# Cross-attention over 32 batches: the SBUF buffers are allocated in another sequence, so that both operands of every projection start at the same place modulo 512 bytes

### What does this kernel compute?

```python
def layernorm(x, gamma, beta):
    mu = jnp.mean(x, axis=-1, keepdims=True)
    var = jnp.mean((x - mu) ** 2, axis=-1, keepdims=True)
    return gamma * (x - mu) * jax.lax.rsqrt(var + EPS) + beta
# state (32, 512, 512), context (32, 77, 512), 16 heads of 64, all float32
xs = layernorm(state, ln_gamma, ln_beta)
xc = layernorm(context, ln_gamma, ln_beta)
q = split_heads(xs @ Wq + bq)        # Wq, Wk, Wv: (512, 1024)
k = split_heads(xc @ Wk + bk)
v = split_heads(xc @ Wv + bv)
scores = jnp.einsum('bhqd,bhkd->bhqk', q, k) * scale
attn = jax.nn.softmax(scores, axis=-1)
o = jnp.einsum('bhqk,bhkd->bhqd', attn, v)
o = o.transpose(0, 2, 1, 3).reshape(B, S, N_HEADS * D_ATT)
return o @ Wo + bo + state           # Wo: (1024, 512)
```

### What does the change do?

The large buffers of `whole` are allocated ahead of the small ones, `k_in` gets 84 instead of 77 elements per pair, and in the second stage `o_s` and `k_s` change their places in the sequence. The instructions, their order and their shapes are as before; the accesses to `k_in` name its first 77 elements per pair.

```diff
+    KEY_PITCH = 84
...
         wq_s = sb(whole, "wq_s", [P, 2, DC, H], F32R)
         wo_s = sb(whole, "wo_s", [P, 2, PAIRS, D], F32R)
         ident = sb(whole, "ident", [P, P])
+        x_in = sb(whole, "x_in", [P, QT, D])
+        x_n = sb(whole, "x_n", [P, QT, D])
+        x_s = sb(whole, "x_s", [P, 2, DC, S], F32R)
+        k_in = sb(whole, "k_in", [P, PAIRS, KEY_PITCH])
         gam = sb(whole, "gam", [P, DC])
         bet = sb(whole, "bet", [P, DC])
         bq_c = sb(whole, "bq_c", [P, PAIRS])
         minus_half = sb(whole, "minus_half", [P, 4])
         eps_c = sb(whole, "eps_c", [P, 4])
-        x_in = sb(whole, "x_in", [P, QT, D])
-        x_n = sb(whole, "x_n", [P, QT, D])
-        x_s = sb(whole, "x_s", [P, 2, DC, S], F32R)
-        k_in = sb(whole, "k_in", [P, PAIRS, KEYS])
         x_stats = sb(whole, "x_stats", [P, QT, 6])
         x_counts = sb(whole, "x_counts", [P, 1])
         x_mv = sb(whole, "x_mv", [P, QT, 2])
...
-    sp.dma_start(g["k_in"][:, :, :], g["k_dram"]...)
+    sp.dma_start(g["k_in"][:, :, 0:g["KEYS"]], g["k_dram"]...)
...
         x_bo = sb(st, "x_bo", [P, QT, D])
+        o_s = sb(st, "o_s", [P, 2, PAIRS, S], F32R)
         q_s = sb(st, "q_s", [P, 2, S])
-        k_s = sb(st, "k_s", [P, PAIRS, W2])
         v_r = sb(st, "v_r", [P, KB, PAIRS, 2, DH])
         prob = sb(st, "prob", [P, 2, QT, 2, KP])
         pT_s = sb(st, "pT_s", [P, PAIRS, QT, 2, KP])
-        o_s = sb(st, "o_s", [P, 2, PAIRS, S], F32R)
         o_out = sb(st, "o_out", [P, 2, D])
         bo_b = sb(st, "bo_b", [P, D])
+        k_s = sb(st, "k_s", [P, PAIRS, W2])
         neg_max = sb(st, "neg_max", [P, 2, QT, 2])
...
-                    nc.vector.tensor_copy(k_s[rows, pairs, cols], k_in[rows, pairs]).then_inc(keys_ready, 1)
+                    nc.vector.tensor_copy(k_s[rows, pairs, cols], k_in[rows, pairs, 0:KEYS]).then_inc(keys_ready, 1)
```

More of the change, by code:

```diff
@@ L119, in load_keys @@
 def load_keys(sp, g, key):
-    sp.dma_start(g["k_in"][:, :, :], g["k_dram"][:, :, bass.ds(key, g["KEYS"])].rearrange("m p c -> p m c")).then_inc(g["k_loaded"], 16)
+    sp.dma_start(g["k_in"][:, :, 0:g["KEYS"]], g["k_dram"][:, :, bass.ds(key, g["KEYS"])].rearrange("m p c -> p m c")).then_inc(g["k_loaded"], 16)
 def x_statistics(nc, dve, g, b, tiles):
```

### What does the profiler show before the change?

One profiled execution on the slowest core, in us unless ns is written; L12 is line 12 of the kernel. 1 busy time (PEld: TensorE's weight loads), 2 busy tenths in 40 slices (PEclk: granted clock), 3 DMA queues, 4 the chain that ended last, 5 costly groups with the idle time before them and its releaser, 6 DMA issues.

```text
span 2208.8 us, 58659 instructions
## 1 busy us (share of the span) xinstructions
PE 2154.6 (98%) x21536; PEld 1801.7 (82%) x21536; DVE 1283.2 (58%) x2727; ACT 1031.4 (47%) x4735; POOL 685.1 (31%) x793
## 2 busy tenths in 40 slices
PE   6999879999999999999999999999999999999998
PEld 5888668888888888888888888888888888888886
DVE  7333365566566666656666665666666566666642
ACT  3222154545545454554445455454545544454551
POOL 2000133333333333333333333333333333333331
PEclk9999989999999999999999999999999999999999
DMA  7333323433444334334334334443343343343421
GB/s 250 113 113 126 106 71 83 101 88 97 100 105 105 94 97 99 96 90 105 93 87 105 88 97 100 105 105 94 97 99 96 91 105 90 90 105 89 97 58 53
DMA packets 187221, 219.61 MB, mean 99 GB/s; under 512 B 51633, under 2 KB 115121, under 8 KB 187185
## 3 DMA queue, kind: packets, MB, share of 16 engines
q1 hardware_dynamic: 178544, 198.13, 35.6%
q10 hardware_dynamic: 8640, 20.98, 2.4%
HBM read 132.00 MB, written 54.53 MB: 84 GB/s over the span
## 4 chain that ended last, share of the span: by engine, by line
PE 85%; DVE 1%; SPq 0%; issue 0%; ACT 0%; DMA 0%; POOL 0%; DVEq 0%; ACTq 0%; POOLq 0%
PE bank L38 22%; PE bank L40 21%; PE bank L39 21%; PE bank L955 12%; PE bank L975 9%; SPq L651 0%; ACT prob L894 0%; DMA x_in<-in_x 0%; DVE o_s L800 0%; DVE x_stats L128 0%; POOL prob L717 0%; DVE x_in L756 0%; DMA x_n<-x_in 0%; POOL x_rstd L146 0%; DVE neg_max L778 0%
## 5 line engine op out<-in xcount | busy, mean ns | idle before, releaser
L717 POOL TENSOR_TENSOR prob<-prob,recip 128x308 f32<-128x308 f32 x512 | 385.1, 762 | 1169.3 <-DVE recip L793 1169.3
L894 ACT ACTIVATE prob<-bank,neg_max 128x77 f32<-128x77 f32 x2048 | 635.6, 336 | 193.6 <-DVE neg_max L778 193.5
L881 ACT ACTIVATE q_s<-bank,bq_c 128x512 f32<-128x512 f32 x256 | 176.4, 689 | 745.1 <-PE bank L40 716.5
L778 DVE TENSOR_REDUCE neg_max<-bank 128x4 f32<-128x308 f32 x512 | 238.9, 478 | 349.6 <-PE bank L955 341.4
L894 ACT ACTIVATION_READ_ACCUMULATOR prob<-bank,neg_max 128x1 f32 x2048 | 440.1, 215 | 0.0
L38 PE MATMUL bank<-wo_s,o_s 128*128 128x512 f32 x1024 | 424.8, 415 | 1.4 <-DVE o_s L800 1.4
L38 PE MATMUL bank<-x_s,wq_s 128*128 128x512 f32 x1024 | 414.4, 405 | 6.9 <-POOL x_s L167 6.6
L40 PE MATMUL bank<-x_s,wq_s 128*128 128x512 f32 x1024 | 406.8, 397 | 0.0
L39 PE MATMUL bank<-x_s,wq_s 128*128 128x512 f32 x1024 | 406.3, 397 | 0.0
L40 PE MATMUL bank<-wo_s,o_s 128*128 128x512 f32 x1024 | 405.4, 396 | 0.0
L39 PE MATMUL bank<-wo_s,o_s 128*128 128x512 f32 x1024 | 405.4, 396 | 0.0
(11 more groups left out here) (79 smaller groups left out, 1954.2 us busy)
## 6 DMA issues: line engine op xcount, KB each, us to landing
v_r<-v_scratch SPq DMA_DIRECT2D x128, 256.0 KB
x_bo<-in_x SPq DMA_DIRECT2D x32, 1024.0 KB, 5.8
out<-o_out SPq DMA_DIRECT2D x128, 256.0 KB, 2.1
x_in<-in_x SPq DMA_DIRECT2D x124, 256.0 KB, 4.5
x_n<-x_in SPq DMA_DIRECT2D x496, 64.0 KB, 2.1
v_scratch<-v_st ACTq DMA_DIRECT2D x20, 512.0 KB, 3.6
k_scratch<-k_st ACTq DMA_DIRECT2D x40, 256.0 KB, 2.1
k_in<-k_scratch SPq DMA_DIRECT2D x32, 308.0 KB, 3.2
```

Of the source, the lines that this page charges most:

```text
L717: pool.tensor_tensor(pr, pr, rc[:, :, None].to_broadcast([P, 4, KEYS]), ALU.mult).then_inc(probs_ready, 1)
L778: nc.vector.tensor_reduce(neg_max[:, p % 2, 2 * h:2 * h + 2, :].rearrange("p t a -> p (t a)"), ps_s[h][:, 0:2 * W2].rearrange("p (t k) -> ...
L881: nc.scalar.activation(q_s[:, p % 2, :].rearrange("d (t q i) -> d q t i", t=QT, q=QUADS), ps_proj[p % 2][:, :].rearrange("d (q t i) -> d q ...
L894: last = nc.scalar.activation(prob[:, p % 2, t, a, 0:KEYS], ps_s[h][:, n * KEYS:(n + 1) * KEYS], ACT.Exp, bias=neg_max[:, p % 2, t, a:a + ...
```

### What were the times without the change?

| | |
|---|---|
| time, median of 3 | 2212.18 us (2210.37 to 2212.5) |
| the profiled execution | 2210.73 us, its span 2208.8 us |
| TensorE matmul, busy | 2154.6 us (98%) |
| TensorE weight load, busy | 1801.7 us (82%) |
| VectorE | 1283.2 us (58%) |
| ScalarE | 1031.4 us (47%) |
| GpSimd | 685.1 us (31%) |
| granted TensorE clock, mean | 0.994 |
| 3072 query projection matmuls, busy | 414.4 + 406.3 + 406.8 us |
| 3072 output projection matmuls, busy | 424.8 + 405.4 + 405.4 us |

### What was expected?

TensorE was taken as the bound, with only the pace of the projection matmuls able to move: 6144 x 1.1 ns = 6.8 us saved, 2212.2 - 6.8 = 2205.4, about 2205 us, range 2192 to 2217 us.

### Faster or slower?

New time over old: 0.9828, so faster.

The changed kernel takes 2173.7 us (median, 2172.48 to 2176.47); the kernel before, run beside it, takes 2212.34 us. The ratio is 0.9828 with a 95% interval of 0.9812 to 0.9843: 38.6 us, or 1.7%, less. The profiled execution's span fell from 2208.8 to 2171.3 us.

The account below looks back on a forecast made before the run.

Parts of the forecast that it names:

- a difference of 1.1 ns: Projection matmuls: 233.2 ns per step in the context against 234.6 and 234.5 ns in the batches, put at 1.1 ns.
- What bounds the kernel: TensorE sets the time, 85% of the chain that ended last; only the pace of the matmuls could move it.
- the large part of the pitch is the same at three distances, so I expect no large gain: Projection matmuls: operands 160 and 96 bytes apart in the batches, 128 in the context, all at 0 afterwards; no large gain.
- 6144 matmuls x 1.1 ns = 6.8 us: Projection matmuls of the 32 batches, 2 x 3072 in a row: 6.8 us saved by the change.
- A distance of 0 is as good as 128: Projection operands: condition for the saving of 6.8 us, that distance 0 gives as good a pace as the context's 128.
- The way to the other side: Projection matmuls: weight load and moving stream at the same place of 512 bytes meet more often, 2219 us; slower 0.16.
- The starts: Operand buffers: places modulo 512 from added sizes, starts rounded to 32 bytes by assumption; query and output weights at 0.

### Why was the prediction wrong?

The prediction was 2205 us with a range of 2192 to 2217; the time is 2173.7 us. The place where it acts was right, and so was the direction, that in part by luck: it rested on a difference of 1.1 ns that is not what acted. The gain was more than five times the one forecast. A step is here the time from the start of one projection matmul to the start of the next.

- **What bounds the kernel: right.** TensorE is the chain, the change touches no instruction, and only the pace of the projection matmuls could move. TensorE's busy time fell by 37.5 us, the whole difference of the spans of 2208.8 and 2171.3 us. The scores (312.5 us before, 312.4 after) and the value products (195.4 and 195.8) did not move, as was said. Their buffers start at a common place before and after; the slices of `k_s` lie 616 bytes apart, though, so that only the first pair of heads has both operands of its scores at one place. The change left these distances as they were.
- **The step that failed: "the large part of the pitch is the same at three distances, so I expect no large gain".** The distances seen before, moving minus stationary operand, were 160, -96 and -128 bytes. Modulo 256 that is 160, 160 and 128, two places and not three, and neither is 0, so their agreement said nothing of distance 0. The main cause of the result is this: with all operands of the projections at the same place modulo 256, matmuls of 512 columns follow each other at 226.67 ns (called locked here), and otherwise at 231 to 235 ns. With two pads put into the old kernel, so that the query and output projections alone came to distance 0, it took 2183.4 us instead of 2211.9; with the changed kernel shifted as a whole by 160 bytes, off every alignment but with distances kept, it took 2173.1 us; with the distances put to 64, 192 and 224 it took 2205.5 us beside 2213.4 us, and four fifths of the gain were gone.
- **The term that was mis-sized.** The sum was 6144 matmuls x 1.1 ns = 6.8 us. The step of the keys fell from 233.3 to 226.7 ns, of the queries from 234.0 to 227.4, of the output from 234.2 to 228.2: 6.0 to 6.7 ns. The 960 projection matmuls of the context were left out of the sum and gave about 5 us: their unlocked pace costs that in the kernel with two pads.
- **The 1.1 ns were read as an effect of the distance, and that stays open.** Over all steps of the trace before the difference is 0.7 to 0.9 ns. The keys stay at 233.3 ns at 32, 224 and 384 bytes, which speaks against it; the output goes from 234.2 ns at 416 to 232.1 at 128, which speaks for it. No run has the keys at 160. Either way it is the small part.
- **"A distance of 0 is as good as 128": wrong.** It is better by 6.6 ns in the keys.
- **The way to the other side, that load and stream reading at the same place meet more often, is excluded.** Its time, 2219 us, also lay outside the stated range. The same place is the good case. A common start is what gives the pace, and with 256 bytes between the operands of the queries their step is 227.9 ns, as good.
- **The starts** were taken as 0 modulo 512 for the weights, from the sizes; they are 128. The distances are as assumed, and the error has no effect: with every buffer moved by 160 bytes the time stayed at 2173.1 us.

7104 projection matmuls x 6.67 ns would be 47 us, and 38.6 came. By the means the steps fell by 6.6 ns for the queries, 6.0 for the output, 6.7 for the keys and 4.4 for the values, which comes to 44 us (an estimate). The means stay above 226.67 ns because behind the groups of scores or value products up to about ten steps of 224 to 236 ns pass before the pace is locked: 9 steps took 2.08 us in one such place, 231 ns each. A second part holds for the two profiled executions alone: the changed kernel's spent 36.6 us at a granted clock of one half, near the beginning and the end of the second stage, and the other 27.5, and about half of these 9 us is lost. It is not shown to come with the change: over all executions the mean granted clock was 0.990 to 0.994 with either kernel.

The Trainium skill, SBUF — State Buffer, section "A bandwidth-pool intuition that's wrong (but worth ruling out)", lists a second, independent read port for LDWEIGHTS beside the one of the moving operand. From two independent ports one would expect that the place of the two operands makes no difference; with two pads as the only edit the time went from 2211.9 to 2183.4 us, and the measurement decides: the pace depends on where the two operands lie relative to each other. Whether the ports are the reason was not shown. The same section says that stalls between users of SBUF are structural and not a sharing of bandwidth. The trace agrees in so far as the step is locked at exactly 226.67 ns in both stages, with different traffic beside it (DMA engines 30% busy in the stretch of the keys, 44 to 46% in two stretches of the batches).

What stays open is the mechanism. A penalty on a matmul whose own two operands are apart, and a meeting of the next weight load with the running stream, were both refuted as the only cause: with each pair at distance 0, but both moving on by 128 bytes at every third matmul, the step was 234.4 ns in the keys (2203.4 us in all), and with load and running stream always at distance 0 it was 231.1 ns (2196.2 us). Off the locked pace the steps repeat in patterns, of 2, 3, 6 or 7 matmuls for instance, which suggests that something passes from one matmul to the next; which unit holds it was not shown. A distance of 96 modulo 256, and distances that are no multiple of 32, were not tried.

### What carries over to other kernels?

Where float32r matmuls of 512 columns, each with its own load of 128 x 128 weights, follow back to back and TensorE is the bound, start the stationary and the moving buffers at the same place modulo 256 bytes, keep every slice and both halves of a split operand on that same place, and get the true starts from the allocator: two pads of 352 and 64 bytes were worth 1.3% here. That several distances give the same pace is no evidence on the distance 0. The pace is read from the starts of neighbouring matmuls over a long run, not from their durations or their busy share, which stayed at 98%.

### What did the runs show of the hardware that was not expected?

- The modulus is 256, not 512: queries at a distance of 256 step at 227.9 ns on the mean and at 226.4 ns over 11 steps that are read to 10 ns; with 32, 64, 128, 160, 192 and 224 (modulo 256) no stretch locked.
- Even locked, 512 columns take 544 periods of 2.4 GHz, 32 more than there are columns. The keys' 233.3 ns at distances of 384, 32 and 224 are 560 periods, 16 more again; why is not shown. The Trainium skill, TensorE: Matmul & The Clock Gate, section "Back-to-back issue gap", gives N / 2.4 + 2.5 ns for an isolated gap, 216 ns at 512 columns; the trace does not agree, by 11 ns: 226.67 ns is the least repeated pace of any run here, all with a 128 x 128 weight load before each float32r matmul.
- At half the clock the surplus is gone. In a stretch of the changed kernel with a granted clock of 1.2 GHz, entered after TensorE had waited for GpSimd (2.66 us, then 0.40 us), the steps are 426.7 ns, which is 512 / 1.2; 544 periods would be 453 ns. In the kernel before, at distance 160, eleven steps at that clock take 426 or 427 ns too; the few longer ones stand beside a wait or behind the scores. So a distance of 160 costs nothing visible at 1.2 GHz, and what sets the pace at 2.4 GHz does not slow down in step with that clock. The changed kernel's timeline of TensorE there, and a stretch of it by `--windows` (the 0.50 is the granted clock, as a share of 2.4 GHz):

```profile
254.45 0.47 PE L38 MATMUL bank<-x_s,wq_s 128*128 128x512 f32 x1 [2.66 <-POOL x_s L168]
...
255.78 0.55 PE L38 MATMUL bank<-x_s,wq_s 128*128 128x512 f32 x1 [0.40 <-POOL x_s L168]
256.13 0.63 PE L39 MATMUL bank<-x_s,wq_s 128*128 128x512 f32 x1
256.56 0.63 PE L40 MATMUL bank<-x_s,wq_s 128*128 128x512 f32 x1
...
258.69 0.63 PE L39 MATMUL bank<-x_s,wq_s 128*128 128x512 f32 x1
```

```profile
256.20:259.40 3.20, 3.20 (x9) 2.19 (x7) 1.02 (x2) 0.00 (x0) 0.00 (x0) 0.50 0.00 0
```

The same of the kernel before, 5 steps in 2.14 us:

```profile
313.71 0.63 PE L39 MATMUL bank<-x_s,wq_s 128*128 128x512 f32 x1
...
315.85 0.63 PE L38 MATMUL bank<-x_s,wq_s 128*128 128x512 f32 x1
```

```profile
313.60:316.20 2.60, 2.60 (x7) 1.95 (x7) 0.18 (x1) 0.67 (x5) 1.96 (x3) 0.50 0.34 90
```
